# Half-height transpositions, one bank for two kinds of rows, and a spread between attention and queries

**Profile.** How to read it: one execution, slowest core, us unless ns; L and a number is a source line. 1 busy time by engine, 2 the same in 40 slices (tenths; PEclk the granted TensorE clock), 3 DMA queues, 4 the chain that set the end, 5 groups by cost and what they waited for, 6 DMA issues and landing times.

```text
span 706.2 us, 20616 instructions
## 1 busy us (share of the span) xinstructions
PE 647.4 (92%) x7846; PEld 302.0 (43%) x7846; DVE 532.2 (75%) x1176; ACT 428.5 (61%) x852; POOL 396.5 (56%) x350
## 2 busy tenths in 40 slices
PE   3898999799999999999999999999989889896786
PEld 1676766444544444444544444444322223231221
DVE  3443456878788988888788988867889998978853
ACT  2354556857566676657576776756656666564542
POOL 7132342165456566565456566555657667575785
PEclk9999999999999999999999999999999999999999
DMA  6232544655565555555566564444656555454442
GB/s 141 61 75 71 130 122 122 169 145 123 136 151 135 136 140 125 127 136 123 133 150 148 123 148 99 98 111 107 149 130 152 120 120 135 102 131 97 107 104 46
DMA packets 32660, 86.16 MB, mean 122 GB/s; under 512 B 7650, under 2 KB 7826, under 8 KB 32562
## 3 DMA queue, kind: packets, MB, share of 16 engines
q1 hardware_dynamic: 32082, 84.64, 50.7%
q0 software_dynamic: 288, 0.19, 0.1%
q10 hardware_dynamic: 192, 0.01, 0.0%
HBM read 34.47 MB, written 16.78 MB: 73 GB/s over the span
## 4 chain that ended last, share of the span: by engine, by line
PE 68%; DVE 13%; ACT 10%; issue 7%; DMA 1%; POOL 1%; DVEq 0%; SPq 0%; ACTq 0%; POOLq 0%
PE bank L1073 25%; PE bank L1059 8%; PE bank L986 5%; PE bank L921 5%; PE bank L974 5%; PE bank L943 4%; PE bank L911 4%; ACT grows L565 3%; DVE z L816 3%; PE bank L1020 3%; PE bank L1006 2%; ACT L543 2%; DVE osb L826 2%; PE bank L1070 2%; DVE x L720 2%
## 5 line engine op out<-in xcount | busy, mean ns | idle before, releaser
L431 POOL TENSOR_TENSOR z<-gbs,x1d 128x512 f32<-128x512 f32 x256 | 320.6, 1275 | 220.7 <-ACT gbs L571 164.8
L1076 PE MATMUL bank<-z,ew 128*64 128x512 f32 x512 | 248.0, 607 | 0.0
L1073 PE MATMUL bank<-z,ew 128*64 128x512 f32 x512 | 247.9, 607 | 0.0
L571 ACT COPY gbs<-bank 128x512 f32<-128x512 f32 x256 | 140.0, 593 | 95.3 <-PE bank L1059 94.4
L816 DVE TENSOR_TENSOR z<-bank,x1d 128x512 f32<-128x512 f32 x256 | 162.9, 677 | 20.4 <-PE bank L1059 20.1
L1059 PE MATMUL bank<-grows,sel 64*64 64x512 f16 x1024 | 89.3, 388 | 28.2 <-DVE z L816 17.0
L422 POOL TENSOR_TENSOR xsq<-xin 128x512 f32<-128x512 f32 x64 | 65.6, 1046 | 81.8 <-DMA xin<-in_x_dram 78.2
L1073 PEld LDWEIGHTS bank<-z,ew 128*64 128x64 f32 x512 | 65.7, 138 | 105.6 <-issue 95.8
L492 ACT COPY xn<-bank 128x512 f32<-128x512 f32 x64 | 34.6, 588 | 68.2 <-PE bank L921 68.2
L676 DVE TENSOR_TENSOR xnT<-bank,rstd 128x512 f32<-128x512 f32 x64 | 41.3, 684 | 39.2 <-PE bank L911 37.0
L1059 PEld LDWEIGHTS bank<-grows,sel 64*64 64x64 f16 x1024 | 24.1, 104 | 97.2 <-issue 34.4
(11 more groups left out here) (138 smaller groups left out, 885.0 us busy)
## 6 DMA issues: line engine op xcount, KB each, us to landing
x1d<-x SPq DMA_DIRECT2D x128, 256.0 KB, 4.5
xin<-in_x_dram SPq DMA_DIRECT2D x64, 256.0 KB, 4.1
x_again<-in_x_dram SPq DMA_DIRECT2D x64, 256.0 KB, 4.1
out_dram<-osb SPq DMA_DIRECT2D x128, 128.0 KB, 2.4
k<-in_const_dram SPq DMA_DIRECT2D x1, 453.5 KB, 3.7
ew_nat<-in_L_ffn_expert_w_dram POOLq DMA_DIRECT2D x2, 64.0 KB, 6.5
sel<-in_const_sel_dram SPq DMA_DIRECT2D x1, 128.0 KB, 3.5
bk_rows<-bk_wide ACTq DMA_DIRECT2D x6, 1.0 KB, 1.7
```

The lines of the kernel that those rows point to most:

```text
L431: pool.tensor_tensor(z[:, 1, i % R_Z, :], gbs[:, i % R_Z, :], x1d[:, g % 2, 1, u * NT:(u + 1) * NT], ALU.mult).then_inc(z_pool, 1)
L571: nc.scalar.copy(gbs[:, i % R_Z, :], bank[:, :]).then_inc(taken_of(("spread", i, 1)), 1)
L1073: pe.matmul(out_bank[0:C, :], ew[:, j, :], z[:, 0, i % R_Z, :], start=False, stop=(j == PAIRS - 1), skip_group_check=True).then_inc(prod_d ...
L1076: pe.matmul(out_bank[C:P, :], ew[:, j, :], z[:, 1, i % R_Z, :], start=False, stop=(j == PAIRS - 1), skip_group_check=True).then_inc(prod_d ...
```

**Timings so far.**

- median of three runs: 706.19 us (705.63 to 706.54)
- profiled execution, its own time: 708.03 us
- its span: 706.2 us
- TensorE matmul busy: 647.4 us (92%)
- VectorE, ScalarE, GpSimd busy: 532.2, 428.5, 396.5 us
- chain that ended last, TensorE / VectorE / ScalarE / issue: 68%, 13%, 10%, 7%
- first and last spread (L1059): 141.5 us, 697.4 us

**Task.**

```python
x = x + conv(ln_c(x))          # linear attention over pixels, 8 heads, 64 channels; x is (4, 64, 128, 128)
t = to_tokens(x)
t = t + ffn(ln_t(t))           # 8 experts, the best two by softmax(ln_t(t) @ router_w + router_b)
x = from_tokens(t)

# conv
k = relu(Wk x + bk); q = relu(Wq x + bq); v = Wv x + bv
context = einsum('bhkn,bhvn->bhkv', k, v)
attended = einsum('bhkv,bhkn->bhvn', context, q)
return Wr attended + br
```

**Patch.** A group of x is turned, and turned back, in sixteen transpositions of 64 rows instead of eight of 128; the two banks now hold the two row halves instead of the two column halves, and both are filled together. Norm rows of x and routing rows are accumulated into the same bank (at different rows of each block of 32), copied once and transposed once; the columns are copied out in two pieces as before. In the third slot the first of the two iterations is spread between attention and queries, and its gates are copied ahead of the queries.

```diff
 def bank_uses():
@@
-                if real(n - L_COLS):
-                    yield "stat_cols", n - L_COLS, 0
-                if real(n - L_ROUTE - L_COLS):
-                    yield "route_cols", n - L_ROUTE - L_COLS, 0
+                if has_rows(n - L_COLS):
+                    yield "cols", n - L_COLS, 0
@@
                     yield from (("attended", n - L_ATTEND, u) for u in range(U))
+                for i in iterations(n, k + 1)[:1]:
+                    yield from (("spread", i, s) for s in range(S))
                 if real(n - L_KEYS):
                     yield from (("queries", n - L_KEYS, s) for s in range(S))
@@
-                if real(n):
-                    yield "stat_rows", n, 0
-                if real(n - L_ROUTE):
-                    yield "route_rows", n - L_ROUTE, 0
-            for i in iterations(n, k + 1):
+                if has_rows(n):
+                    yield "rows", n, 0
+            for i in iterations(n, k + 1)[1 if k == 2 else 0:]:
                 yield from (("spread", i, s) for s in range(S))
@@ ScalarE
-            def take_back(g, u):
+            def take_back(g, h):
...
-                nc.scalar.copy(xn[:, g % 2, u * NT:(u + 1) * NT], bank[:, :]).then_inc(taken_of(("back", g, u)), 1)
+                nc.scalar.copy(xn[:, g % 2, :].rearrange("p (a h n) -> p a h n", h=2, n=C)[:, :, h, :],
+                               bank[:, :].rearrange("p (a n) -> p a n", n=C)).then_inc(taken_of(("back", g, h)), 1)
+            def take_cols(n):
+
+                bank = when_filled(act, ("cols", n, 0))
+                columns = bank[:, 0:U * P].rearrange("p (a r) -> p a r", r=W)
+                g = n - L_ROUTE
+                if real(g):
+                    upto(act, gate_dve, (g // 2 - 2) * N_GATE + 8)
+                    half = g % 2 * U * NJ
+                    ins = nc.scalar.copy(lg[:, g // 2 % 2, half:half + U * NJ, :], columns[:, :, 0:NLG])
+                if real(n):
+                    upto(act, xstat_dve, n * N_XSTAT)
+                    ins = nc.scalar.copy(xs[:, :, :], columns[:, :, NLG:NROW])
+                ins.then_inc(taken_of(("cols", n, 0)), 1)
@@
-                        if real(n):
-                            take_stat_rows(n)
-
-                    for i in iterations(n, k + 1):
+                        if has_rows(n):
+                            take_rows(n)
+
+                    if k == 2:
+                        for i in iterations(n, k + 1)[:1]:
+                            copy_gates(i)
+                        if real(n - L_KEYS):
+                            for s in range(S):
+                                take_queries(n - L_KEYS, s)
+
+                    for i in iterations(n, k + 1)[1 if k == 2 else 0:]:
                         copy_gates(i)
@@ VectorE
-            def normalise(g, u):
-                bank = when_filled(dve, ("turned", g, u))
+            def normalise(g, s):
+                bank = when_filled(dve, ("turned", g, s))
...
-                dve.tensor_tensor(xnT[:, g % 2, u, :, 1:P + 1].rearrange("p j (s c) -> p j s c", s=S),
-                                  bank[:, :].rearrange("p (j s c) -> p j s c", j=NJ, s=S),
-                                  halves(rstd[:, g % 2, u, :]).unsqueeze(3).to_broadcast([P, NJ, S, C]), ALU.mult
-                                  ).then_inc(taken_of(("turned", g, u)), 1)
+                dve.tensor_tensor(xnT[:, g % 2, :, :, 1 + C * s:1 + C * s + C].rearrange("p u j c -> p (u j) c"),
+                                  bank[:, :].rearrange("p (a c) -> p a c", c=C),
+                                  rstd[:, g % 2].rearrange("p u (j s) -> p (u j) s", s=S)[:, :, s].unsqueeze(2)
+                                  .to_broadcast([P, U * NJ, C]), ALU.mult
+                                  ).then_inc(taken_of(("turned", g, s)), 1)
@@ TensorE
-            def turn_x(g, u):
...
-                for j in range(NJ):
-                    ins = pe.transpose(bank[:, j * P:(j + 1) * P],
-                                       xin[:, g % R_X, u * NT + j * P:u * NT + (j + 1) * P], eye)
-                ins.then_inc(filled_of(use), 1)
+            def turn_x(g):
...
+                for a in range(U * NJ):
+                    for s in range(S):
+                        rows = slice(C * s, C * s + C)
+                        ins = pe.transpose(banks[s][:, a * C:(a + 1) * C], xin[rows, g % R_X, a * P:(a + 1) * P],
+                                           eye[rows, rows])
+                        if a == U * NJ - 1:
+                            ins.then_inc(filled_of(uses[s]), 1)
-            def turn_back(g, u):
...
+            def turn_back(g):
...
+                for s in range(S):
+                    when_taken(pe, ("turned", g, s))
+                for a in range(U * NJ):
+                    for h in range(2):
+                        rows = slice(C * h, C * h + C)
+                        ins = pe.transpose(banks[h][:, a * C:(a + 1) * C],
+                                           xnT[rows, g % 2, a // NJ, a % NJ, 1:P + 1], eye[rows, rows])
+                        if a == U * NJ - 1:
+                            ins.then_inc(filled_of(uses[h]), 1)
-            def rows_of(use, tile, squares, w, w_square):
+            def make_rows(n):
...
+                parts = []
+                if real(n):
...
+                    parts += [(xin[:, n % R_X, :], mean_w), (xsq[:, :], square_w)]
+                g = n - L_ROUTE
+                if real(g):
...
+                    parts += [(x1[:, g % R_X1, :], route_w[:, :]), (x1sq[:, :], route_square_w)]
...
+            def to_columns(n):
...
                 for u in range(U):
-                    ins = pe.transpose(bank[:, u * P:(u + 1) * P], rows[:, u, :], eye)
+                    ins = pe.transpose(bank[:, u * P:(u + 1) * P], rows_sb[:, u, :], eye)
@@
                         if real(n - L_ATTEND):
                             attend(n - L_ATTEND)
+                        for i in iterations(n, k + 1)[:1]:
+                            broadcast(i)
                         if real(n - L_KEYS):
                             make_queries(n - L_KEYS)
```

More of the change, by code:

```diff
@@ L32 @@
 NLG = SE + 2 * S
+NROW = NLG + 2 * S
 PPB = HW // (S * NP)
@@ L61, in iterations, with has_rows @@
     return [j for j in range(i, i + PER_SLOT) if 0 <= j < ITERS]
+def has_rows(n):
+    return real(n) or real(n - L_ROUTE)
 def bank_uses():
@@ L120, in constants @@
     for s in range(S):
-        for k, col in enumerate((0, S, SE, SE + S)):
+        for k, col in enumerate((NLG, NLG + S, SE, SE + S)):
             means[half == s, k, col + s] = 1.0 / C
@@ L186, in metaformer_block @@
         xsq = sb("xsq", [P, NP])
-        stat_rows = sb("stat_rows", [P, U, P])
+        rows_sb = sb("rows_sb", [P, U, P])
         xs = sb("xs", [P, U * NJ, 2 * S])
@@ L204, in metaformer_block @@
         x1sq = sb("x1sq", [P, NP])
-        route_rows = sb("route_rows", [P, U, P])
         lg = sb("lg", [P, 2, QJ, NLG])
@@ L419, in square_x @@
                     if g:
-                        when_filled(pool, ("stat_rows", g - 1, 0))
+                        when_filled(pool, ("rows", g - 1, 0))
                 half = xin[:, g % R_X, u * NT:(u + 1) * NT]
@@ L483, in take_queries @@
                                      ).then_inc(taken_of(("queries", g, s)), 1)
-            def take_back(g, u):
-                bank = when_filled(act, ("back", g, u))
+            def take_back(g, h):
+                bank = when_filled(act, ("back", g, h))
                 if g >= 2:
@@ L491, in take_back, with take_rows @@
                         when_filled(act, ("keys", g - 2, s))
-                nc.scalar.copy(xn[:, g % 2, u * NT:(u + 1) * NT], bank[:, :]).then_inc(taken_of(("back", g, u)), 1)
[L494 to L505, removed]
+                nc.scalar.copy(xn[:, g % 2, :].rearrange("p (a h n) -> p a h n", h=2, n=C)[:, :, h, :],
+                               bank[:, :].rearrange("p (a n) -> p a n", n=C)).then_inc(taken_of(("back", g, h)), 1)
+            def take_rows(n):
+                bank = when_filled(act, ("rows", n, 0))
+                nc.scalar.copy(rows_sb[:, :, :].rearrange("p u n -> p (u n)"), bank[:, 0:U * P]
+                               ).then_inc(taken_of(("rows", n, 0)), 1)
+            def take_cols(n):
[10 more added lines that the diff above has]
+                ins.then_inc(taken_of(("cols", n, 0)), 1)
             def root_x(g):
@@ L510, in root_x @@
                 nc.scalar.activation(xstat[:, 4, :], xstat[:, 3, :], ACT.Sqrt).then_inc(xstat_root, 1)
[L512 to L525, removed]
             def square_x1(g, u):
@@ L530, in square_x1 @@
                 if g:
-                    when_filled(act, ("route_rows", g - 1, 0))
+                    when_filled(act, ("rows", g - 1 + L_ROUTE, 0))
                 nc.scalar.activation(x1sq[:, u * NT:(u + 1) * NT], x1[:, g % R_X1, u * NT:(u + 1) * NT], ACT.Square
@@ L597, in _ @@
```

(84 more changed lines are left out.)

**Predicted.** TensorE was taken to bound the kernel, busy nine tenths or more mid-run. Savings of 0.55 us in each of 15 full steps (8) and 0.15 in each of 16 before (2.4), together 10 us, gave 696 us, range 687 to 705.

**After the run.** The edit saved 1.4% of the run time.

The changed kernel took 695.86 us (median of four, 694.51 to 700.32) against 706.37 us before (705.63 to 708.09): a ratio of 0.9855, 95% interval 0.9818 to 0.9892, so 10.5 us faster. In a second, later comparison it took 698.44 us against 703.93 us: 0.9917, 0.9890 to 0.9944, 5.5 us faster. The profiled execution had a span of 694.4 us (before 706.2) and took 696.26 us. The profiled execution before lay above its median (708.03 us), so the spans differ by 11.8 us and the medians by 10.5.

A forecast was written before the change was run, and what follows sets the result against it.

The forecast's parts named there:

- The price of the halves: Each turn of x or back: sixteen half transpositions at 34 ns, 0.55 us instead of 0.9, saving 0.35 us per turn.
- the strongest way to slower: 64x128 weight loads don't run side by side, each half transposition costs 0.11 us: about 755 us; slower overall given 0.12.
- The first slot: Full step: turn of x and shared column transposition save 0.56 us, about 0.2 kept, since the fourth spread awaits column copies.
- The turn back keeps its 0.35: nothing near it waits: Turn back in a full step: its whole saving of 0.35 us stays, as nothing near it waits.
- The moved spread: nothing: Slot with attention and queries: moving the first spread gains nothing; the last spread starts when VectorE's residual frees its bank.
- The steps ahead: The 16 steps before the full ones: 0.15 us saved each, 2.4 in all, as turn back awaits both normalised halves.

**Why the total was right, and which steps were not.**

The forecast was 696 us, from 10 us saved; the kernel measured 695.86 us, 10.5 us less than before. In a later comparison the same kernel saved 5.5 us. The total came out so close by luck, as errors in the sum offset each other. A full step was forecast 0.55 us shorter and is 0.42. By the two profiles the 15 full steps saved 5.2 us and not 8, the steps ahead of them 4.8 and not 2.4, of which one pause of TensorE in the kernel before, with the slower stretch behind it, is 3.5, and the two steps behind them 1.7, for which nothing was forecast.

**The main cause.** TensorE sets the time, and its stream got shorter: the turn back runs as half transpositions side by side, and two kinds of rows share one bank and one transposition. A full step takes 19.33 us instead of 19.75, in both comparisons, and 15 of them and two more behind gave 6.9 us of the 11.8 by which the two profiled spans differ. By parts, of the 0.42 us: 0.16 from the shared bank (both turns made whole again, the stretch from keys to experts stays at 3.13 us against 3.29 before), 0.18 from the turn back in halves (made whole, a step takes 19.51), 0.08 from the moved spread (put back, 19.41), nothing from the turn of x in halves. Ahead of the full steps the turn back in halves is worth 0.35 us a step.

**The price of the halves: right.** The forecast was sixteen half transpositions in 0.55 us in place of eight whole ones in about 0.9. They take 0.64 us in place of 0.97 and 1.03. The Trainium skill, TensorEngine Tiling (Array Packing), Key Properties, says that different tiles can load weights and multiply in parallel. The trace agrees: a half costs 0.04 us of TensorE's time against 0.12 to 0.13 for a whole, so the strongest way to slower, weight loads that don't run side by side, fell.

**The first slot: right in size, not in source.** Of the shorter turn of x and the shared column transposition together, about 0.2 us was to be kept in a full step, because the last spread waits for the column copies on ScalarE. 0.16 was. But the shared bank reaches that end without the halves; with both turns made whole the stretch is equally long (1.86 us from the column transposition to the bias products behind the spreads), so all 0.33 us of the turn of x are waited away.

**"The turn back keeps its 0.35: nothing near it waits": this step failed.** In full steps it keeps 0.18 (made whole, most steps take 19.38 us; in halves, 19.09 and 19.31 in turn: 0.29 and 0.07). The saved 0.39 brings attention and queries forward, but the last spread of that slot needs a bank that VectorE's residual frees, and VectorE works without a break from the sums through statistics, gates and products to the residual. The stretch from attention to the experts grew from 2.92 to 3.12 us. With three small statistics left out of VectorE's chain it fell to 2.92 and the step to 19.12 us, the kernel to 694.77 us beside 698.44. The prediction had seen this wait, for the moved spread, but did not ask whether the turn back stood ahead of the same event; the trace before already had VectorE without idle time from the sums to the residual (5.87 us).

**"The moved spread: nothing": half right.** In its own slot it is nothing. But ScalarE copies one iteration's gates and the queries sooner, and so reaches the exponentials and the gate rows sooner; that is worth 0.17 us in every second step, one slot later.

**The steps ahead: 0.15 us each was too little.** Where nothing pauses they take 6.49 us instead of 6.74 and 8.20 instead of 8.57, 0.25 to 0.37 less. The turn back in halves does it, with 0.35. The wait that was forecast for it, for both normalised halves, is there but costs only about 0.1: with the turn of x alone in halves a step takes 6.84 us instead of 6.74, as the sums behind that turn wait for the keys on ScalarE anyway and the turn back starts 0.12 to 0.17 us later.

**What stays open.** In the first 150 us TensorE pauses in places for up to 1.9 us, waiting for nothing that the profile shows, and can then run at a granted clock of 0.7 to 0.8 for a while. In the profile before, one such step cost 3.5 us (10.28 against 6.74 to 6.83 of its neighbours), in the first profile of the change none as long, in its later profile one of 10.56 us. So between 5.5 and 10.5 us saved, some microseconds are probably pauses and not the change's parts; how many can't be told, as the kernel before took 706.37 us in the first comparison and 703.93 in the later, and was profiled in the first alone. No run tried what causes the pauses. The traces point at the loading of TensorE's own program. A pause of 1.05 to 1.86 us stands ahead of the same instruction, the fifth of the 32 sum products of the ninth step with keys, in all five profiles of kernels with the early stream of the changed one. And of the 22 pauses of 0.15 us or more without a shown cause, between 27 and 150 us in all eight profiles, 21 ended 1.2 to 1.6 us after a 16 KB transfer on DMA queue 8 had ended, which the page of the profile lists as "instruction". The pauses also blur what the totals say of the parts: with the spread put back alone the kernel saved 2.9 us, far less than its 19.41 a step would give, and its early steps show pauses too (9.56 and 10.61 us); the verdicts on the parts rest on the steps.

**What to carry to other kernels.**

When work on the fullest engine gets shorter, follow each saving to the next event on that engine that another engine releases, and see whether the saved work stands ahead of that event's own start or only beside its wait: two savings ahead of the same wait don't add up. A bank ring of fixed order makes such events periodic, so a mean step cut at fixed marks shows within a hundredth of a microsecond what a part is worth, where totals differ by several microseconds for other reasons. An operation that is moved off a busy chain has to be priced where it lands.

**What the runs showed of the hardware.**

- Two of VectorE's small operations (128x16) took 0.17 and 0.18 us with GpSimd idle and 0.96 and 1.19 us beside GpSimd's 128x512 products, so a harmless-looking move cost 0.97 us a step. A reciprocal of the same size took 0.25 us either way. The Trainium skill, SBUF — State Buffer, SBUF: two separate sides, states that GpSimd and some of VectorE's operations, those with two SBUF inputs among them, share a port pair by an exclusive lock, which whichever starts first holds for its whole instruction. The times agree: one GpSimd product takes 1.02 to 1.28 us here, and the two slow operations ended within 0.1 us of the end of one (298.20 and 299.42 us; the products at 298.17 and about 299.4). The lock itself is in no row.
- Behind a pause of TensorE of 1.58 us, and at a granted clock of 0.72 over 6 us, the attention took 1.98 us instead of 1.09, 1.8 times as long, which is near the lower of the two clock levels (1.2 GHz) for most of the time that it ran. Behind a pause of 1.05 us ahead of the same instruction, in another profile, the granted clock was 1.00.
- Pauses of TensorE early in the kernel, with no cause that the profile shows, stand at the same instruction in kernels with the same stream, and 21 of 22 ended 1.2 to 1.6 us after a 16 KB transfer on the queue of instructions had ended. That they wait for the program is argued from this, not tried.
